# The transpose of the quantised feed-forward weight three slots later, the MLP transposes of batch 0 one slot later

**Profile.** The page is one execution under the profiler, slowest core; times in us unless marked ns, Lnnn a source line. Parts: engine busy times, 40 slices in busy tenths (PEclk is TensorE's granted clock), DMA queues, the critical chain, the costliest instruction groups (busy, mean ns, idle before and its releaser), DMA issues.

```text
span 264.3 us, 8423 instructions
## 1 busy us (share of the span) xinstructions
PE 220.4 (83%) x3241; PEld 149.6 (57%) x3241; DVE 184.4 (70%) x831; ACT 174.4 (66%) x300; POOL 155.2 (59%) x203
## 2 busy tenths in 40 slices
PE   4996767989697978997789799698788939899994
PEld 4653244655474645765565466476566625489754
DVE  7978994759756574798565478757896864959432
ACT  5675457886769767679777667867575827744530
POOL 8053206788876676568787755878755836112063
PEclk9996899999979999999999999799999988999999
DMA  5755733440551035004402510440000500001012
GB/s 143 185 158 142 199 86 92 120 125 4 151 137 41 15 106 141 2 21 114 115 15 74 133 43 4 122 125 5 4 5 0 163 5 2 1 0 42 0 42 79
DMA packets 26258, 19.56 MB, mean 74 GB/s; under 512 B 4453, under 2 KB 26090, under 8 KB 26218
## 3 DMA queue, kind: packets, MB, share of 16 engines
q1 hardware_dynamic: 24770, 18.88, 26.3%
q10 hardware_dynamic: 1448, 0.14, 0.4%
HBM read 3.42 MB, written 1.05 MB: 17 GB/s over the span
## 4 chain that ended last, share of the span: by engine, by line
PE 49%; DVE 23%; ACT 18%; issue 7%; DMA 1%; ACTq 1%; DVEq 0%
DVE masked_s L1438 8%; ACT pe_ring L1088 6%; PE acc L647 6%; PE acc L490 5%; PE sc L628 5%; PE sc L469 4%; PE misc L363 4%; PE sc L450 4%; PE acc L505 3%; PE sc L432 2%; PE misc L526 2%; PE acc L517 2%; ACT pl_ring L1095 2%; PE misc L549 2%; DVE rest L1362 1%
## 5 line engine op out<-in xcount | busy, mean ns | idle before, releaser
L1438 DVE CUSTOM_DVE_ANT_0 masked_s<-sc,mask_band 128x192 bf16<-128x192 f32 x192 | 56.9, 353 | 24.7 <-PE sc L432 24.4
L1088 ACT ACTIVATE pe_ring<-sc 128x1024 f32<-128x1024 f32 x56 | 57.5, 1027 | 18.9 <-PE sc L450 18.6
L940 POOL TENSOR_SCALAR_AFFINE_SELECT pe_ring<-pe_ring 128x512 f32<-128x512 f32 x48 | 30.7, 640 | 36.0 <-ACT pe_ring L1088 35.8
L1095 ACT ACTIVATE pl_ring<-sc 128x1024 f32<-128x1024 f32 x32 | 32.8, 1024 | 14.1 <-PE sc L469 14.1
L948 POOL TENSOR_SCALAR_AFFINE_SELECT pl_ring<-pl_ring 128x1024 f32<-128x1024 f32 x32 | 35.0, 1094 | 10.4 <-ACT pl_ring L1095 10.4
L490 PE MATMUL acc<-pe_ring,v 128*32 128x128 f32 x896 | 37.3, 286 | 0.0
L942 POOL TENSOR_SCALAR_AFFINE_SELECT pe_ring<-pe_ring 128x512 f32<-128x512 f32 x48 | 30.8, 641 | 0.0
L450 PE MATMUL sc<-stack 64*128 64x128 bf16 x448 | 22.9, 223 | 4.5 <-DVE maxc L1438 3.9
L490 PEld LDWEIGHTS acc<-pe_ring,v 128*32 128x32 f32 x896 | 21.7, 111 | 8.1 <-issue 1.0
L450 PEld LDWEIGHTS sc<-stack 64*128 64x128 bf16 x448 | 13.2, 96 | 18.9 <-issue 18.2
L432 PE MATMUL sc<-stack 64*64 64x192 bf16 x384 | 17.5, 258 | 4.7 <-DVE maxc L1438 3.5
(11 more groups left out here) (195 smaller groups left out, 465.6 us busy)
## 6 DMA issues: line engine op xcount, KB each, us to landing
stack<-parts SPq DMA_DIRECT2D x96, 128.0 KB, 2.5
stack<-zeros SPq DMA_DIRECT2D x11, 128.0 KB, 2.7
rest<-L_attn_x SPq DMA_DIRECT2D x4, 256.0 KB, 3.8
out<-phi_q SPq DMA_DIRECT2D x4, 256.0 KB, 2.3
xn_all<-L_attn_x SPq DMA_DIRECT2D x3, 256.0 KB, 4.6
w<-L_attn_W SPq DMA_DIRECT2D x2, 256.0 KB, 3.3
xn_all<-L_attn_x SPq DMA_DIRECT2D x4, 64.0 KB, 2.0
stack<-c_cols SPq DMA_DIRECT2D x16, 16.0 KB
```

The source lines that it names most:

```text
L940: pool.affine_select(out=prev, in_=prev, pattern=[[0, 4], [-1, C]], compare_op=ALU.is_gt, fill=0.0, base=0, channel_multiplier=1)
L1088: nc.scalar.activation(dst, src, ACT.Exp).then_inc(sc_free(use), 1)
L1095: nc.scalar.activation(pl_ring[:, lt % RL, :], sc_of(use)[:, :], ACT.Copy).then_inc(sc_free(use), 1)
L1438: ins = nc.vector.tensor_tensor_reduce(out=masked_s[:, g % 2, o:o + w], in0=sc_of(use)[:, o:o + w], in1=mask, scale=1.0, scalar=2 * NEG, o ...
```

**Starting point.**

| | before |
|---|---|
| median of 3 runs | 263.46 us (262.58 to 263.66) |
| profiled execution, own time | 266.1 us |
| profiled execution, span | 264.3 us |
| mean granted clock of TensorE | 0.967 |
| busy share PE, DVE, ACT, POOL | 83%, 70%, 66%, 59% |
| exponential of one score tile on ACT (line 1088), mean | 1027 ns |

**Task.**

```python
xn = _layernorm(x, axis=-1)
x = x + _L0_attn_ref(xn, ...) + _L0_ffn_ref(xn, weight, bias)

# _L0_attn_ref
xn = _ln(x, g1, b1)
attn_out = _swa(xn, Wqkv_a, bqkv_a, Wp_a, bp_a)        # window 128, softmax over 128 keys back
ssm_out = _linattn(xn, Wqkv_s, bqkv_s, Wo_s, bo_s)     # causal linear attention, chunks of 128
mixed = (attn_out + ssm_out) @ Wo + bo
x1 = x + mixed
h = _ln(x1, gm, bm)
mlp = jax.nn.gelu(h @ W1 + b1m, approximate=False) @ W2 + b2m
return x1 + mlp

# _L0_ffn_ref
xq = fake_quant_fp8(x)          # one scale for the whole tensor, from its largest value
wq = fake_quant_fp8(weight)
return jnp.einsum('bsd,od->bso', xq, wq) + bias
```

**Patch.** With B = 4 and 14 tiles a batch, NTILE is 56. VectorE quantises the weight in slot 53 and not 52 (nothing else of VectorE's stands between the two places). TensorE's transpose of it goes from slot 53 to 56, ScalarE's copy from 54 to 57. TensorE's transposes of batch 0's normalised hidden input go from slot 53 to 54, ScalarE's copy of them from 54 to 55, where it now stands ahead of ScalarE's normalisation of batch 1.

```diff
     AMAX_AT = (B - 1) * NT + 1
-    QUANT_W_AT = NTILE - 4
+    QUANT_W_AT, TURN_W_AT = NTILE - 3, NTILE
     QUANT_AT = [NTILE - 1, NTILE, NTILE + 1]
     STATS_AT = [(B - 1) * NT, (B - 1) * NT + 5, (B - 2) * NT + MIX_AT + 1]
     ROOT_AT = NTILE - 5
-    NORM_AT = [ROOT_AT + 1, NTILE - 1]
+    NORM_AT = [NTILE - 3, NTILE - 1]
...
                 if s == AMAX_AT + B + 2:
                     spread_amax()
-                if s == QUANT_W_AT + 1:
+                if s == TURN_W_AT:
                     turn_quantised_weight()
...
-                if s == QUANT_W_AT + 2:
+                if s == TURN_W_AT + 1:
                     wait_misc_full(act, "wqT")
                     nc.scalar.activation(wqT[:, :], misc_of("wqT")[:, 0:C // 2].bitcast(BF16), ACT.Copy)\
                         .then_inc(misc_free("wqT"), 1)
-                if s == NORM_AT[1]:
-                    norm_hidden(1)
                 for b in range(2):
                     if s == NORM_AT[b] + 2:
                         columns_in(b)
+                if s == NORM_AT[1]:
+                    norm_hidden(1)
```

**After the run.** About level: a run takes 0.49% less time than it did.

| | before | after |
|---|---|---|
| median of 20 runs | 263.55 us | 262.77 us |
| ratio after to before, 95% interval | | 0.9951 (0.9928 to 0.9974) |
| profiled execution, own time | 266.1 us | 265.44 us |
| profiled execution, span | 264.3 us | 263.7 us |
| busy share PE, DVE, ACT, POOL | 83%, 70%, 66%, 59% | 84%, 70%, 66%, 58% |

The change takes 0.5% off, about 1.3 us (0.0049 x 263.55), with 0.7 to 1.9 us in the interval. The forecast was 4.6 us. The ratio leaves out executions more than 1.5% above the fastest of their kernel (1 of 20 before, and 4 of 20 after, the profiled one among them), so it is lower than the quotient of the two medians, 0.997.

A forecast was written before the change was run, and what follows sets the result against it. TensorE, held up by VectorE, was taken as the bound where the change acts: 5.5 us earlier, less about 1 us for GpSimd's masks, leaves about 4.6 us; 263.46 - 4.6 = 258.9 us, range 257.3 to 261.0.

The forecast's parts named there:

- The old stall: In slot 53 TensorE idles 4.71 us for the quantised weight's transpose; slot 54's work was to fit into that time.
- What then gates the copy: Batch 0's hidden-input transposes wait until 214.43, not 215.94; with scores, exponential and copy, first MLP product near 217.2.
- The loss to GpSimd: GpSimd's masks beside VectorE's weight work and head normalisation lengthen some 2.3 us by about 1 us, leaving 4.6 us.
- It shifts along: From the first MLP product to 229.59 the order is nearly the same, so the stretch moves earlier as a whole.
- a later fall of the clock: Several short waits lower the clock in the saturated tail, costing up to 10 us; about 266 us at 7; slower 0.05.
- The tail: At the kernel's end TensorE is busy 10.00 of 10 us and has no slack to swallow the gain.

**Why the prediction was wrong.**

The forecast was 258.9 us (257.3 to 261.0); the measured time is 262.77 us. The direction was right, the size was off by more than a factor of three: about 1.3 us instead of 4.6. Below, "zero" is the start of VectorE's four normalisations of batch 0's hidden input, and times are counted from it in each trace.

- **The old stall.** It was said that TensorE idles 4.71 us for a weight whose consumer comes much later, and that slot 54's work fits into that gap. It does: the scores, the value product, the state product and the first transposes of attention unit 14 (the last but one of 16 blocks of tokens) all ran before 214.92, and the weight's transpose no longer waits.
- **What then gates the copy.** It was said that only the transposes of the hidden input still wait for VectorE, and that the copy of them lands about 4.6 us after zero (the terms given add up to 4.51). It landed at 217.83 + 0.59 - 213.68 = 4.74 us. The path was right; that the number is so close is partly luck, as the normalisations took 2.15 us and not the 1.83 that were put in.
- **The loss to GpSimd: the term that was mis-sized.** VectorE's work beside the masks was said to cost about 1 us more, by the ratio of 1.83 to 1.11 us of four instructions with and without masks beside them. That ratio on the 2.3 us of work named would have been 2.3 x (1.83 / 1.11 - 1) = 1.5 us, so the loss was put too low even by its own rule. From zero to the end of the weight's quantisation the work grew by 2.45 us (5.73 against the 3.28 of before), 0.32 of it in the normalisations. The rule itself was wrong too: an instruction that met a mask was not slowed in proportion, it ended 0.08 to 0.15 us behind the mask, and one of 0.27 us became one of 1.18. The attention transposes ahead of the first MLP product stand behind this work, and TensorE idled 2.41 us for it, so the product started 6.85 us after zero and not 5.6. The Trainium skill, "SBUF — State Buffer", section "Who interferes with whom", says that VectorE and GpSimd have one pair of ports in common, held for a whole instruction by whichever comes first, and wanted by VectorE in its two-port modes or with two SBUF inputs beside a GpSimd instruction that reads SBUF. The trace agrees: the delayed weight instructions end just behind a mask, and the reciprocal from PSUM isn't delayed (0.34 us). The mask starts first in two of the three cases; in the third the two starts are 0.01 us apart.
- **"It shifts along": the step that failed.** From the first MLP product to the third the order was said to be nearly the same, so that the gain carries over. The stretch took 8.48 us and not 6.84. The new stall of 2.41 us was followed by TensorE's lower clock, and the first product took 2.90 us instead of 1.88. The prediction named a later fall of the clock as the way to end slower, but its sum had nothing for it; it came, with the granted clock at 0.66 over 220 to 224. With ten products of constants put into the stall the clock stayed at 1.00 and the stretch took 6.86 us. The Trainium skill, "TensorE: Matmul & The Clock Gate", section "What's actually happening", says that the gate has only two settings and follows how busy TensorE has lately been; the trace agrees with 0.66 in the stretch that follows one with 1.88 busy us in 4.
- **The tail.** It was said to have no slack and pass the gain on. It does: from the third product to the last sum the kernels before and after take 31.92 and 31.93 us. The saturated tail was also where the fall of the clock was feared; it didn't fall there, but ahead of it.

The sum from the traces: 4.6 us forecast, less 1.3 for the product that came later than forecast, less 1.64 for the clock, is 1.66 us, which is what the two traces differ by; the timed runs say 1.3 us.

**The main cause of the measured outcome** is that GpSimd's masks now run beside VectorE, and take back most of what the removed stall gives. Filling the old gap brought the masks of the last tiles forward, onto VectorE's normalisation and weight work, which TensorE's next step stands behind. With the masks of the last two score tiles and the last linear tile cut to 8 of each 128 columns, VectorE's stretch fell from 5.73 to 3.32 us, the stall fell from 2.41 to 0.30 us, the clock stayed at 1.00, and the kernel took 0.9815 of the time before (0.9736 to 0.9894). With the masks whole and the weight's quantisation behind the head normalisation it took 0.9819 (0.9747 to 0.9891). Either is about the 4.6 us that were forecast (0.9825), and in the traces the third product comes 3.87 and 3.55 us earlier than in the changed kernel. Within that, the low clock is 1.61 us by the run that filled the stall. What gain there is comes in large part from the weight's transpose no longer holding TensorE up: with only that part of the change the kernel took 0.9921 (0.9877 to 0.9966), which can't be told from the 0.9951 of the whole, and in its trace the last sum ends, counted from zero, 1.12 us earlier than before the change, against 1.66 us with the whole.

**What to carry to other kernels.**

When a stall is taken away on one engine, write down what each other engine does in the time that it used to be idle, and against whom: here GpSimd's idle 5.2 us had shielded VectorE. Price such a meeting by what is left of GpSimd's instruction when VectorE's begins (here up to 1.09 us), not by a ratio. And a stall that is halved rather than removed may still bring the low clock, as the one that went from 4.71 to 2.41 us did, so the work between the new stall and the next full stretch is to be priced at that level too; first ask whether what stands ahead of the awaited result (here a weight needed much later) can go behind it.

**What the runs showed of the hardware.**

- A VectorE instruction of 0.27 us took 1.18 us beside a GpSimd mask and ended 0.08 us behind it. The wait shows as duration, not as idle time: over 214.92 to 220.29 VectorE counts as busy for 5.20 of 5.37 us. Two instructions that read PSUM beside a GpSimd instruction were not delayed (0.34 and 0.42 us).
- The clock fell after a stretch of 5.37 us (214.92 to 220.29) in which TensorE had idled 0.96 and 2.41 us, with work in between. The same stretch with ten products of constants in it left the clock at 1.00, and so did one with idle pieces of 0.63 and 0.30 us, in the kernel with the small masks.
